# Two units of values in one block, and two buffers for Q and K, in a causal attention stage

**Profile.** One profiled execution on the slowest core, in us unless ns is written; L12 is line 12 of the kernel. 1 busy time (PEld: TensorE's weight loads), 2 busy tenths in 40 slices (PEclk: granted clock), 3 DMA queues, 4 the chain that ended last, 5 costly groups with the idle time before them and its releaser, 6 DMA issues. The chain is left out here.

```text
span 2798.5 us, 61428 instructions
## 1 busy us (share of the span) xinstructions
PE 2592.8 (93%) x22724; PEld 1365.1 (49%) x22788; DVE 2099.6 (75%) x6645; ACT 1747.2 (62%) x2377; POOL 720.4 (26%) x1201
## 2 busy tenths in 40 slices
PE   6967889859998699999999999999999999999688
PEld 5855667648997233333333333333333333333278
DVE  5546889836664788888888888888888888888056
ACT  5944656536666166776766766766766766776433
POOL 3643555535554110110110110110110110110143
PEclk9987999989999599999999999999999999999899
DMA  7779887667745902101112102202102102000384
GB/s 235 261 232 213 249 233 201 172 175 228 227 155 181 237 5 55 47 9 55 57 31 55 51 5 55 77 11 55 51 5 55 51 5 55 6 5 11 95 253 140
DMA packets 207915, 300.85 MB, mean 108 GB/s; under 512 B 26844, under 2 KB 161280, under 8 KB 207584
## 3 DMA queue, kind: packets, MB, share of 16 engines
q1 hardware_dynamic: 205408, 292.92, 36.9%
q10 hardware_dynamic: 2208, 4.00, 0.6%
HBM read 192.76 MB, written 104.09 MB: 106 GB/s over the span
## 5 line engine op out<-in xcount | busy, mean ns | idle before, releaser
L1004 ACT ACTIVATE causal_probs<-causal_s_bank 128x1024 f32<-128x1024 f32 (+3 forms) x1280 | 1087.1, 894 | 457.9 <-PE causal_s_bank L895 311.0
L1059 DVE TENSOR_REDUCE causal_part<-causal_m_bank 128x1 f32<-128x512 f32 x1536 | 977.5, 684 | 128.5 <-PE causal_m_bank L948 121.6
L948 PE MATMUL causal_m_bank<-causal_KA,causal_QA 96*128 96x512 bf16 (+3 forms) x2560 | 776.7, 356 | 26.6 <-DMA causal_KA<-k_parts 18.9
L895 PE MATMUL causal_s_bank<-causal_QA,causal_KA 108*128 108x512 bf16 (+3 forms) x2560 | 705.9, 348 | 2.2 <-ACT causal_probs L1004 1.7
L925 PE MATMUL causal_o_bank<-causal_probs,causal_V 128*17 128x512 f32 (+3 forms) x5120 | 591.8, 534 | 0.4 <-ACT causal_probs L1004 0.4
L1055 DVE CUSTOM_DVE_ANT_0 causal_junk<-causal_m_bank,causal_mask_q 128x128 bf16<-128x128 f32 (+3 forms) x1024 | 446.4, 486 | 112.1 <-PE causal_m_bank L948 94.9
L948 PEld LDWEIGHTS causal_m_bank<-causal_KA,causal_QA 96*128 96x128 bf16 x2560 | 204.3, 97 | 646.4 <-DVE causal_part L1059 306.7
L1046 DVE CUSTOM_DVE_ANT_0 window_junk<-window_m_bank,window_mask_q 128x192 bf16<-128x192 f32 x1024 | 292.2, 353 | 77.9 <-PE window_m_bank L944 63.8
L895 PEld LDWEIGHTS causal_s_bank<-causal_QA,causal_KA 108*128 108x128 bf16 x2560 | 242.1, 98 | 193.4 <-ACT causal_probs L1004 24.2
L1109 POOL TENSOR_SCALAR causal_neg<-causal_top 128x16 f32<-128x16 f32 x64 | 17.1, 268 | 1233.4 <-DVE causal_top L1066 1233.4
L944 PE MATMUL window_m_bank<-window_KA,window_QA 96*128 96x192 bf16 x1024 | 160.2, 260 | 49.1 <-DMA window_KA<-k_parts 26.3
(11 more groups left out here) (154 smaller groups left out, 3059.4 us busy)
## 6 DMA issues: line engine op xcount, KB each, us to landing
window_QA<-q_parts SPq DMA_DIRECT2D x90, 256.0 KB, 4.9
window_KA<-k_parts SPq DMA_DIRECT2D x90, 256.0 KB, 5.2
causal_QA<-q_parts SPq DMA_DIRECT2D x90, 256.0 KB, 4.4
causal_KA<-k_parts SPq DMA_DIRECT2D x90, 256.0 KB, 5.1
window_V<-values SPq DMA_DIRECT2D x32, 544.0 KB, 8.2
q_parts<-first_parts SPq DMA_DIRECT2D x32, 384.0 KB, 2.9
k_parts<-first_parts SPq DMA_DIRECT2D x32, 384.0 KB, 2.8
q_parts<-middle_parts SPq DMA_DIRECT2D x32, 384.0 KB, 2.8
```

The source lines that it names most:

```text
L895: last = pe.matmul(bank[:, off:GW], KA[0:ROWS + TOPS, buf, j, PAD + kb * P:PAD + (kb + 1) * P], QA[0:ROWS + TOPS, buf, j, PAD + g * GW + o ...
L948: last = pe.matmul(bank[:, h * n:(h + 1) * n], q_tile(t, j + h), KA[0:ROWS, buf, j + h, PAD + c * GW:PAD + c * GW + n], start=True, stop=True)
L1004: act.activation(probs[:, n_pv % 2, 2 * half:2 * half + 2, off:GW], s_bank[:, n_half % 2, :, off:GW], ACT.Exp, scale=score_scale).then_inc ...
L1059: ins = dve.tensor_reduce(part[:, j, t, c:c + 1], bank[:, 0:n], AX, ALU.max)
```

**Timings so far.**

| What | Value |
|---|---|
| median of three runs | 2787.55 us (2781.47 to 2788.93) |
| profiled execution, its own time | 2800.26 us |
| span of the trace | 2798.5 us |
| TensorE matmuls (PE) busy over the span | 2592.8 us, 93% |
| VectorE (DVE) busy | 2099.6 us, 75% |
| ScalarE (ACT) busy | 1747.2 us, 62% |
| causal values, L925, x5120 | 591.8 us busy |
| causal scores, L895, x2560 | 705.9 us busy |
| causal jobs, L948, x2560 | 776.7 us busy |
| maxima of whole tiles, L1059, x1536 | 977.5 us busy, 684 ns each |
| exps, L1004, x1280 | 1087.1 us busy, 894 ns each |
| loads of causal K, x90, 256 KB each | 5.1 us from issue to landing |

**Reference program.**

```python
q = split_heads(x @ Wq) + pos[None, None]
k = split_heads(x @ Wk) + pos[None, None]
v = split_heads(x @ Wv)
scores = jnp.einsum('bhqd,bhkd->bhqk', q, k) * DIM_K ** (-0.5)
causal_mask = jnp.triu(jnp.ones((S, S), dtype=bool), k=1)
scores = jnp.where(causal_mask[None, None], m_inf, scores)
attn = jax.nn.softmax(scores, axis=-1)
out = jnp.einsum('bhqk,bhkd->bhqd', attn, v)
```

**Modification.** In the causal stage the values of units v - 1 and v are both issued in the slot of v when v is odd, and none when v is even. `probs` has four buffers in place of two, and the waits of the exps on the values go by four. Q and K have two buffers in place of three; the rows of step k + 1 are loaded when the scores of step k - 1 are done. The window stage keeps its form.

```diff
@@ def attention_phase(nc, con, w, scr, tag, windows, score_scale):
+    BUFS = 3 if windows else 2
+    P_RING = 2 if windows else 4
+    V_LAG = 1
...
-        probs = m.sb("probs", [P, 2, HG, GW])
+        probs = m.sb("probs", [P, P_RING, HG, GW])
...
-            if 0 <= n - LEAD - 1 < STEPS * U:
-                order.append(((n - LEAD - 1) // U, "values", (n - LEAD - 1) % U))
+            v = n - LEAD - V_LAG
+            pair = (v,) if windows else (v - 1, v) if v % 2 else ()
+            order += [(x // U, "values", x % U) for x in pair if 0 <= x < STEPS * U]
...
-                load_own(2)
+                if BUFS > 2:
+                    load_own(2)
...
-                    if u < 2 and 0 <= k < STEPS - 2:
-                        load(sp, k + 2, (k + 2) % BUFS, qk_in[(k + 2) % BUFS], operands=(u,))
+                    coming = k + BUFS - 1
+                    if u < 2 and k >= 0 and 2 <= coming < STEPS:
+                        load(sp, coming, coming % BUFS, qk_in[coming % BUFS], operands=(u,))
...
-                                             probs[:, n_pv % 2, j, off:GW], start=first, stop=(u == last_unit[g]))
+                                             probs[:, n_pv % P_RING, j, off:GW], start=first, stop=(u == last_unit[g]))
...
-                            if n_pv >= 2 and half == 0:
-                                act.wait_ge(pv_done, n_pv - 1)
-                            act.activation(probs[:, n_pv % 2, 2 * half:2 * half + 2, off:GW],
+                            if n_pv >= P_RING and half == 0:
+                                act.wait_ge(pv_done, n_pv - P_RING + 1)
+                            act.activation(probs[:, n_pv % P_RING, 2 * half:2 * half + 2, off:GW],
```

More of the change, by code:

```diff
@@ L42 @@
 LOWS = 4
-BUFS = 3
 Q_BLOCKS = [0, 1, 0, 1, 2, 0]
@@ L746, in next_values @@
         def next_values(n):
-            v = n - LEAD - 1
+            v = n - LEAD - V_LAG
             if windows:
@@ L754, in slots @@
         def slots():
-            return [(n, (n - LEAD) // U, (n - LEAD) % U) for n in range(STEPS * U + LEAD + 2)]
+            return [(n, (n - LEAD) // U, (n - LEAD) % U) for n in range(STEPS * U + LEAD + 1 + V_LAG)]
         def exp_at(k):
@@ L765, in copied_in @@
         def copied_in(n):
-            return [(k, g) for k in range(STEPS) for g in range(QG) if k * U + LEAD + last_unit[g] + 1 == n]
+            return [(k, g) for k in range(STEPS) for g in range(QG) if k * U + LEAD + last_unit[g] + V_LAG == n]
         def arrivals(k):
@@ L921, in values @@
                                                  V[:, buf, g * (GW // WQ) + n, k % NG * HG + j, :],
-                                                 probs[:, n_pv % 2, j, n * WQ:(n + 1) * WQ], start=True, stop=True)
+                                                 probs[:, n_pv % P_RING, j, n * WQ:(n + 1) * WQ], start=True, stop=True)
                     else:
```

**Estimate beforehand.** The prediction took TensorE to bound the causal stage: 64 us gained from pairing, 96 us given back in waits, so 32 us slower. It forecast 2818 us, range 2745 to 2865.

**After the run.** The edit cost 2.3% of the run time.

The kernel became slower: 2852.01 us (median of 4 runs, 2846.7 to 2854.7) against 2784.51 us (4 runs, 2777.67 to 2788.93), a ratio of 1.0234 with a 95% interval of 1.0210 to 1.0258, or 67.5 us more.

The account below looks back on a forecast made before the run.

Parts of the forecast that it names:

- TensorE is the limit of the causal stage: Causal stage: TensorE was taken as the limit, busy 458.64 of 460 us, against VectorE 392.20 and ScalarE 321.80.
- A pair saves one entry and one exit, 0.20 us: TensorE's blocks of values: joining two units saves 0.09 us entry and 0.11 exit, 64 us over 320 pairs.
- The change hands back 0.3 us per pair in waits: TensorE between paired blocks: uneven work adds waits of 0.2 to 0.5 us per pair, likeliest 0.3, 96 us in all.
- the first hold: Three banks of maxima, between blocks: the eighth maximum needs the fifth freed, 3.7 us, against some 3.2 us of TensorE issue.
- the second hold: Two banks of scores, between blocks: the fourth pair of scores needs the second exp; no separate size given.
- VectorE runs dry during a block: VectorE, already idle 0.34 us at one unit's block, runs dry for longer during a paired block of 1.8 us.
- Two buffers for Q and K and four for the exps cost nothing: Q and K rows start 20 slots (50 us) ahead, issued within 15 us, costing nothing; exp buffers only make room.
- The other way, in which the backlog absorbs the unevenness down to 0.05 us per pair: Causal stage: bank backlog and light diagonal units absorb the unevenness; 48 us kept, 2740 us; chance of faster 0.28.

**Why the prediction was right in direction and short by half.**

The main cause of the outcome: with the values of two units in one block, VectorE and ScalarE get nothing new for 1.85 us and run dry; afterwards TensorE, with only jobs (the scores whose maxima VectorE takes) and scores to issue, catches up with them and waits until they have emptied a bank (three for the maxima, two double banks for the scores). TensorE's waits rose from 1.02 to 8.65 us in a step of 104 to 108 us, while the pair shortened its own work by only 3.67 us. The steps behind these numbers, each constant within a run to 0.1 us:

| Kernel | step, us | TensorE's own work | its waits |
|---|---|---|---|
| before | 104.11 | 103.09 | 1.02 |
| changed | 108.07 | 99.42 | 8.65 |
| changed, maxima over half the columns | 102.24 | 99.42 | 2.82 |
| changed, exps over half the columns | 105.77 | 99.42 | 6.35 |
| changed, both short | 99.42 | 99.42 | about 0 |
| one unit in each slot, both short | 103.09 | 103.09 | 0 |

The own work of each order is the step of its run with both short, and the waits are the difference. (With the pair and both short the trace still shows 0.23 us of idle time a step, so that own work may be up to that much less.) 8.65 - 1.02 - 3.67 = 3.96 us a step is the loss; in 15 to 16 steps that is some 61 of the measured 67.5 us, and 4.6 us more lie in the last half step, where only exps and values are left.

**TensorE is the limit of the causal stage: right.** It was busy 458.64 of 460 us before (1240 to 1700 us of its trace). With the work of both other engines shortened and the old order kept, the step fell by only 1%.

**A pair saves one entry and one exit, 0.20 us: right, and a tenth too high.** The measured saving is 3.67 us in 20 pairs, 0.18 us each. A block of one unit takes 0.98 to 0.99 us to the next start, one of two units 1.85, and each has a gap of 0.09 us ahead of it; so a second unit adds 0.87, and the other 0.11 of the first are the exit. The gaps stand where TensorE goes from matmuls over the whole array to the values, which write 17 columns for each of four heads side by side, and back. The Trainium skill, page "TensorEngine Tiling (Array Packing)", section "Key Properties", says that a change of the tiling mode drains TensorE; these gaps, 0.09 us going in and 0.11 coming out, agree, and they are what the pair halves. The values are also float32 where the rest is bf16, but the type alone does not make the gap: the bf16 matmuls that write 12 columns (the turned maxima), too, start about 0.09 us late behind the job before them, with both engines' work shortened (1818.25 to 1818.77 us for two matmuls of 0.22).

**The change hands back 0.3 us per pair in waits: the mechanism was right, this term was sized too low.** The waits grew by 7.63 us a step, 0.38 us per pair: 122 us in 320 pairs, not 96. With 0.18 in place of 0.20 saved, the net loss is 0.20 us per pair, or 63 us, against the 0.10 and 32 us of the forecast (whose 2787.55 + 32 makes 2820 us, not 2818; and the measured 2852 us lies inside the range of 2745 to 2865). The estimate had two holds between two blocks of heavy units: the eighth maximum cannot be issued before the fifth is taken, 3.7 us after the block, and the fourth pair of scores waits for the second exp. It set some 3.2 us of TensorE's work against the 3.7, but eight jobs and eight matmuls of scores over 512 columns need 16 x 0.22 = 3.5 us, and in the place that has them (1900.94 to 1904.94 us, 4.00 us) 3.81 with maxima and exps over half the columns: there the first hold costs at most 0.19 us. Both holds are real, but act elsewhere. Between two blocks of full units (1804.65 to 1808.47 us) there are only six jobs; the 3.82 us there, where 14 matmuls and an entry need 3.13, come from scores that wait 0.41 and 0.25 us for exps, the second hold. That 3.82 is near the 3.7 of the first hold is chance. Where eight jobs go with four scores on small diagonal tiles (1827.61 to 1831.61 us), the fifth and the sixth job wait for VectorE: 4.00 us, against 3.20 with maxima and exps over half the columns. Over one step after the change, 19 such stretches between blocks are 0.08 to 0.89 us longer than with both engines' work shortened, 0.43 in the mean, and the blocks themselves are as long: all of the waiting lies between the blocks, where the forecast put it, and nine stretches with 0.49 us or more carry most of it.

The two waits also add up instead of hiding in one another: with the maxima short the step fell by 5.83 us, with the exps short by 2.30, with both by 8.65, slightly more than the sum. In the two places above they arise apart.

**VectorE runs dry during a block: right.** Its idle time ahead of the first maximum after a block was 0.34 us in one place of the kernel before and 1.23 and 1.47 us in two places near it after. Over one step it waited for TensorE's jobs 25 times before, 0.56 us in the mean and at most 1.5, and 23 times after, 0.84 us in the mean and at most 1.9. The mean load would not tell: VectorE is busy 88.0 of 108.1 us and ScalarE 72.4. The Trainium skill, page "Perfetto Trace Analysis", section "Matmuls", advises to rotate matmul groups through different PSUM banks, so that the reading of one overlaps the next group. The kernel does so with three banks, and this case shows where it ends: a maximum takes about 0.65 us, so three full banks are under 2 us of work, and a block of 1.85 us plus the 0.43 us until the next maximum can begin is longer than that. The banks were not even full: when the block at 1802.81 us began, VectorE had 1.04 us of work left (until 1803.85), and 1.04 + 1.23 idle is the 2.27 us of the block and the 0.43 behind it. That is also why it ran dry for 0.34 us at a block of one unit (0.99 + 0.43 us), which three full banks would have covered.

**Two buffers for Q and K and four for the exps cost nothing: right.** With these alone, one unit in each slot, the kernel took 2785.0 us, 0.9989 of the kernel before (0.9965 to 1.0013), with a step of 104.11 us in both. The lead of 20 slots is 52 us (104.11 / 40 = 2.60 us a slot) and not 50 at 2.48, which changes nothing.

**The other way, in which the backlog absorbs the unevenness down to 0.05 us per pair, did not come about:** the change added 0.38. With maxima and exps over half the columns the saving was kept: the paired kernel then took 2692.8 us, and the one with one unit in each slot 2748.3.

What was shown is that shortening VectorE's or ScalarE's work removes the waits, and that nothing but the pairing brings them. Whether more banks would do the same is not shown: `s_bank`, `m_bank` and `o_bank` take eight banks between them (four, three and one), and no run had another ring. Nor did a run vary the place of the values among the jobs and scores, which could spread the work without a larger ring.

**What to carry to other kernels.**

Joining small blocks on the limiting engine saves their entries and exits, here 0.18 us per pair, but it also sets the length of time in which the engines it feeds get nothing. Before joining, compare that length with the work that the fed engine has in hand when the block begins, not with its mean load. The ring of buffers (buffers x time of one) bounds that work from above; here it was 1.04 us of a possible 1.95. To learn what a reordering saves and what it costs, run both orders once with the fed engines' work cut down: where these runs show no wait of the limiting engine, their difference is the pure saving, and what is left of the measured difference is waiting.

**What the runs showed of the hardware that was not expected.**

- TensorE's waits are under-reported where they are short. The trace of the kernel before shows 5.2 us of waits in 1500 us, about 0.36 us a step, where the comparison with both other engines shortened gives 1.02; after the change it shows 50.8 us, about 3.7 a step (4.4 with all idle time of TensorE), where the comparison gives 8.65. A matmul over 512 columns has 0.38 us in the trace, but the next one starts 0.22 us after it, so a wait of up to 0.16 us behind each matmul leaves no mark. The Trainium skill, page "TensorE: Matmul & The Clock Gate", section "Back-to-back issue gap", gives about 216 ns from one to the next for an isolated matmul over 512 columns, and about 131 ns for a sustained stream of weight loads and matmuls. This case is such a stream, and its 0.22 us agrees with the first figure and not with the second.
- TensorE's granted clock stayed at 1.00 (2.4 GHz) in all seven kernels' steady stretch from 1240 to 2280 us, also after the change, where 8% of the step is waits: none of the differences between the steps comes from the clock.
